# Two-layer graph network on one core: POOL makes three of five fetched tiles, and DVE evicts R whole

### Which function is being tuned?

```python
h = jnp.maximum(_layernorm(x, axis=-1), 0.0)
x = x + ((1.0 + eps) * h + segment_sum(h[src], dst)) @ W + b          # first layer
h = jnp.maximum(_layernorm(x, axis=-1), 0.0)
msg_in = concatenate([h[row], h[col], edge_attr, u[batch[row]]], axis=1)
agg = segment_sum(relu(msg_in @ W1.T + b1), row)                      # second layer
x = x + relu(concatenate([h, agg, u[batch]], axis=1) @ W2.T + b2)
```

### What does the change do?

POOL makes tiles 0, 1 and 2 of the five HE tiles, one turn behind its fetches, and raises a semaphore of its own (he_pooled); DVE makes tiles 3 and 4. TensorE, and POOL before it reuses a slot of XG, wait for both. DVE copies all 1024 columns of R in one instruction, with one semaphore (rt_ready) in place of two; ScalarE copies nothing of R. TensorE waits for the whole of RT ahead of the first product with w0, and ahead of the next turn's first transpose into ps0. The second layer is as it was.

```diff
+BY_POOL = 3
...
             def fast_pool(pool):
+                def pooled_h(t):
+                    q = t % 2
+                    pool.wait_ge(stat_x, t + 1)
+                    if t >= 2:
+                        pool.wait_ge(r_made, t - 1)
+                    for c in range(BY_POOL):
+                        last = nc.gpsimd.tensor_scalar(HE[:, q, c, :], XG[:, t % G_SLOTS, c, :], ST[:, q, 8 + c, 1:2], 0.0,
+                                                       ALU.subtract, ALU.max)
+                    last.then_inc(he_pooled, 1)
+
                 for t in range(NB):
                     pool.wait_ge(pair_in[t % PAIR_SLOTS], 64 * (t // PAIR_SLOTS + 1))
                     if t >= G_SLOTS:
                         pool.wait_ge(he_made, t - G_SLOTS + 1)
+                        pool.wait_ge(he_pooled, t - G_SLOTS + 1)
                     for c in range(TILES):
...
                                             ALU.subtract).then_inc(rel_ready, 1)
+                    if t >= 1:
+                        pooled_h(t - 1)
+                pooled_h(NB - 1)
...
                     dve.wait_ge(stat_x, t + 1)
                     if t >= 2:
                         dve.wait_ge(r_made, t - 1)
-                    for c in range(TILES):
+                    for c in range(BY_POOL, TILES):
...
                         if i >= 1:
                             dve.wait_ge(z_made, i)
-                        nc.vector.tensor_copy(RT[:, HALF:], ps[0][:, HALF:]).then_inc(rt_right, 1)
+                        nc.vector.tensor_copy(RT[:, :], ps[0][:, :]).then_inc(rt_ready, 1)
...
                     if 0 <= i + 1 < NB:
                         normalise(i + 1, 0)
-                    if 0 <= i < NB:
-                        act.wait_ge(r_made, i + 1)
-                        if i >= 1:
-                            act.wait_ge(z_made, i)
-                        nc.scalar.copy(RT[:, 0:HALF], ps[0][:, 0:HALF]).then_inc(rt_left, 1)
                     if 0 <= i + 1 < NB:
                         normalise(i + 1, 1)
...
                         for j in range(CHUNKS):
                             if j % 4 == 0:
                                 pe.wait_ge(h_ready, 2 * i + j // 4 + 1)
-                                if i >= 1:
-                                    pe.wait_ge(rt_right if j else rt_left, i)
+                                if i >= 1 and j == 0:
+                                    pe.wait_ge(rt_ready, i)
...
                     if i < NB:
                         pe.wait_ge(he_made, i + 1)
+                        pe.wait_ge(he_pooled, i + 1)
                         pe.wait_ge(onehot, i + 1)
...
+                        pe.wait_ge(rt_ready, i + 1)
                         for half in range(2):
-                            pe.wait_ge(rt_right if half else rt_left, i + 1)
                             at = slice(half * HALF, (half + 1) * HALF)
                             last = nc.tensor.matmul(ps[1][:, at], w0s[:, :], RT[:, at], start=False, stop=True,
                                                     skip_group_check=True)
                         last.then_inc(z_made, 1)
```

More of the change, by code:

```diff
@@ L300, in gnn_kernel @@
             he_made = sem("he_made")
+            he_pooled = sem("he_pooled")
             onehot = sem("onehot")
@@ L303, in gnn_kernel @@
             r_made = sem("r_made")
-            rt_left = sem("rt_left")
-            rt_right = sem("rt_right")
+            rt_ready = sem("rt_ready")
             z_made = sem("z_made")
@@ L688, in fast_tensor @@
                         last.then_inc(z_made, 1)
-                pe.wait_ge(rt_left, NB)
-                pe.wait_ge(rt_right, NB)
+                pe.wait_ge(rt_ready, NB)
                 pe.wait_ge(x1t_ready, NB)
```

### What did one profiled run look like?

One profiled execution on the slowest core, in us unless ns is written; L12 is line 12 of the kernel. 1 busy time (PEld: TensorE's weight loads), 2 busy tenths in 40 slices (PEclk: granted clock), 3 DMA queues, 4 the chain that ended last, 5 costly groups with the idle time before them and its releaser, 6 DMA issues.

```text
span 1051.8 us, 16834 instructions
## 1 busy us (share of the span) xinstructions
PE 941.2 (89%) x4865; PEld 654.3 (62%) x4865; DVE 552.2 (53%) x1654; ACT 634.3 (60%) x1377; POOL 700.5 (67%) x743
## 2 busy tenths in 40 slices
PE   0389999999999999639999999999999999999997
PEld 0266666666666666426766666666666666667664
DVE  3599999999999999312222232222322232223221
ACT  0389999999999999704444444444434444444443
POOL 1677666666666662077777777777777777777760
PEclk9999999999999999859999999999999999999999
DMA  2568888888888886565777776777778777777772
GB/s 68 125 190 243 254 242 234 250 234 238 250 233 242 238 253 194 160 192 143 207 210 233 229 202 207 234 229 202 209 224 235 212 207 215 241 215 209 211 219 101
DMA packets 259630, 221.83 MB, mean 211 GB/s; under 512 B 66109, under 2 KB 229377, under 8 KB 259538
## 3 DMA queue, kind: packets, MB, share of 16 engines
q1 hardware_dynamic: 237170, 175.14, 56.7%
q0 software_dynamic: 22144, 45.40, 15.3%
q10 hardware_dynamic: 224, 0.20, 0.1%
HBM read 143.59 MB, written 77.07 MB: 210 GB/s over the span
## 4 chain that ended last, share of the span: by engine, by line
POOL 39%; PE 36%; issue 13%; ACT 7%; DMA 2%; DVE 0%; SPq 0%; POOLq 0%; ACTq 0%
POOL YG L444 20%; POOL YS L451 17%; PE ps L673 10%; PE ps L686 9%; ACT X1T L617 5%; PE pw L665 5%; PE ps L681 4%; PE ps L677 2%; POOL XG L432 2%; PE ps L727 2%; PE pw L745 1%; PE ps L722 1%; ACT H L592 1%; DMA YS<-h_scratch,pair_windows 1%; PE pw L773 1%
## 5 line engine op out<-in xcount | busy, mean ns | idle before, releaser
L432 POOL DMA_INDIRECT XG<-in_x_dram,pair_windows x245 | 244.6, 998 | 131.6 <-issue 62.3
L444 POOL DMA_INDIRECT YG<-h_scratch,pair_windows x245 | 234.2, 956 | 118.0 <-issue 74.4
L451 POOL DMA_INDIRECT YS<-h_scratch,pair_windows x196 | 205.0, 1046 | 59.7 <-issue 59.7
L561 DVE TENSOR_TENSOR XR<-ZR,XR 128x1024 f32<-128x1024 f32 x49 | 60.1, 1226 | 289.4 <-DMA XR<-x1t_scratch 259.6
L580 ACT ACTIVATE H<-XD,NMR,RX 128x128 f32<-128x128 f32 x392 | 164.1, 523 | 3.1 <-DVE NMR L487 3.1
L627 ACT ACTIVATE ZR<-ps,c_cols 128x1024 f32<-128x1024 f32 x49 | 54.6, 1114 | 166.5 <-PE ps L732 166.5
L592 ACT ACTIVATE H<-pw,NMR,RX 128x128 f32<-128x128 f32 x392 | 142.0, 474 | 1.1 <-DVE NMR L487 1.1
L673 PE MATMUL ps<-OH,HE 128*128 128x368 f32 (+1 forms) x392 | 125.4, 463 | 0.0
L727 PE MATMUL ps<-OH,M 128*128 128x368 f32 (+1 forms) x392 | 124.0, 459 | 0.0
L727 PEld LDWEIGHTS ps<-OH,M 128*128 128x128 f32 x392 | 74.5, 190 | 55.9 <-issue 23.4
L543 DVE TENSOR_SCALAR OHT<-DB,consts_sb 128x64 f32<-128x64 f32 x98 | 21.8, 273 | 160.2 <-DMA DB<-in_dst_dram 148.9
(11 more groups left out here) (93 smaller groups left out, 1586.6 us busy)
## 6 DMA issues: line engine op xcount, KB each, us to landing
XD<-in_x_dram SPq DMA_DIRECT2D x49, 512.0 KB, 4.4
x1t_scratch<-X1T SPq DMA_DIRECT2D x49, 512.0 KB
h_scratch<-H SPq DMA_DIRECT2D x49, 512.0 KB
YD<-h_scratch SPq DMA_DIRECT2D x49, 512.0 KB, 6.1
XR<-x1t_scratch SPq DMA_DIRECT2D x49, 512.0 KB
out_dram<-XR SPq DMA_DIRECT2D x49, 512.0 KB, 7.0
EA<-in_eaT_dram SPq DMA_DIRECT2D x98, 160.0 KB
XG<-in_x_dram,pair_windows POOLq DMA_INDIRECT x245
```

The lines of the kernel that those rows point to most:

```text
L432: nc.gpsimd.indirect_dma_start(out=XG[:, t % G_SLOTS, c, :], out_offset=None, in_=x, in_offset=bass.IndirectOffsetOnAxis(ap=PW[:, t, c, 0: ...
L444: nc.gpsimd.indirect_dma_start(out=YG[:, t % E_SLOTS, c, :], out_offset=None, in_=h1_dram, in_offset=bass.IndirectOffsetOnAxis(ap=PW[:, t, ...
L451: nc.gpsimd.indirect_dma_start(out=YS[:, t % E_SLOTS, c, :], out_offset=None, in_=h1_dram, in_offset=bass.IndirectOffsetOnAxis(ap=PW[:, t, ...
```

### What were the times without the change?

| | |
|---|---|
| time, median of 3 | 1054.7 us (1051.91 to 1055.79) |
| the profiled execution | 1053.85 us, span 1051.8 us |
| granted TensorE clock, mean | 0.983 |
| TensorE busy (matmul) | 941.2 us, 89% |
| DVE busy | 552.2 us, 53% |
| ScalarE busy | 634.3 us, 60% |
| POOL busy | 700.5 us, 67% |
| DVE busy from 20 to 380 us | 338.50 of 360.00 us |
| TensorE busy from 20 to 380 us | 320.68 of 360.00 us |
| ScalarE, POOL busy from 20 to 380 us | 318.57 us, 241.23 us |

### Faster or slower?

New time over old: 1.0401, so slower.

| | before | after |
|---|---|---|
| time, median | 1053.4 us (1051.91 to 1055.79, 4 runs) | 1096.0 us (1094.73 to 1098.28, 4 runs) |
| ratio | | 1.0401, 95% interval 1.0378 to 1.0423 |
| one turn of the first layer, mean over 48 | 8.00 us | 8.81 us |
| one turn in the steady part, 150 to 380 us | 7.99 us | 8.72 us |
| POOL busy, whole span | 700.5 us | 805.7 us |

The change made the kernel 42.5 us slower. A turn is read from the starts of the copies of R: 49.6 to 433.8 us before, 49.9 to 472.7 us after, over 48. So 38.6 us lie between the first and the last turn of the first layer. TensorE ran at the full granted clock (1.00) in the stretch from 150 to 380 us in both.

What follows compares the result with a forecast made beforehand. The prediction took the first layer's chain of waits, TensorE almost throughout, as the bound. R's handover, 0.42 us longer in each of 49 turns, adds 20.6 us, other changes being mostly off the chain: 1075 us, range 1066 to 1087.

Steps and rivals of the forecast that it cites:

- The longer handover of R: First layer, R's copy from PSUM by DVE alone: about 1.23 us, L686 starts 0.42 us later each turn, 20.6 us in all.
- the prediction's sum: First layer: 49 turns, each 0.42 us longer, give 20.6 us more and a forecast of 1075 us.
- POOL's tiles fit: POOL, first layer: three tiles at an estimated 0.3 to 0.5 us fit its idle 1.46 us, 1.88 in the longer turn.
- the case named: Slow side, POOL in the first layer: tiles over 0.6 us would add 10 us or more; no separate chance given.
- DVE's full queue as the true limit: First layer: DVE's queue sets the spacing; 0.10 us off each turn, some 5 us, for 1050 us; no separate chance given.

### Why was the prediction wrong: three tiles did not fit on POOL?

The measured outcome is 1096.0 us against 1053.4 us, 42.5 us slower. The prediction was 1075 us with an upper end of 1087: the direction was right, and the loss was about twice the forecast.

**The main cause: POOL's queue.** POOL fetches the rows of x and, after the change, also makes three of five tiles of HE (mean subtracted, clamped at zero) in each turn. In the first layer its turn is then five fetches with their gaps (6.2 us), the small subtraction rel (0.24), three tiles (2.10) and 0.17 us before the next fetch, together 8.7 us, and the steady turn from copy to copy of R measured 8.72 us, against 7.99 before. The fetched rows then land late. In one turn read, DVE waited 1.20 us for them, its statistics released ScalarE's deviations (SD) late, X1T stood behind SD in ScalarE's queue, and TensorE waited 0.80 us for X1T. With two tiles on POOL in place of three the kernel took 1075.6 us, with four it took 1126.0 us. With three tiles and R evicted in halves as before it took 1090.8 us, so the tiles made alone cost 38 us.

**The longer handover of R, 0.42 us a turn: right.** The prediction extended DVE's 0.69 us for 512 columns to 1.23 us for 1024, and had the product with w0 start 0.42 us later. The copy took 1.23 us and TensorE waited 0.44 us in the turn read. With R evicted whole and all tiles left on DVE, the turn was 8.40 us and the kernel took 1073.2 us, for which the prediction's sum gives 1075.

**POOL's tiles fit: the step that failed.** The prediction gave POOL 1.46 us of idle time in a turn, 1.88 us in the longer one, and put a tile at 0.3 to 0.5 us, from 0.26 us for 5 columns. The idle time was right: with R evicted whole and all tiles on DVE, POOL was idle for 1.86 us in a turn. The tile was mis-sized: 0.70 us (702 ns at least, 704 at the median of 147). The gap of 0.17 us behind the tiles was left out. Three tiles and this gap need 2.27 us, 0.39 us over what there was, and 49 x 0.39 = 19 us on top of 1075 is 1094 us, against 1096.0 measured. That this comes so close is in part luck: the steady turn grew from 8.40 to 8.72 us, 0.32 and not 0.39, and the rest lies at the start, where the first turn took 10.60 us, and behind the first layer. The prediction named the case (a tile over 0.6 us adds 10 us or more), but its range ended 12 us above the forecast, which with the gap counted is a tile of (1.88 + 12 / 49 - 0.17) / 3 = 0.65 us; 10 us is a tile of 0.64. The trace had no row for a wide elementwise instruction on POOL, and an estimate without one, with 0.1 us a tile between it and the case named, needed a range that held the far side.

The Trainium skill has a rule on this. GPSIMD Engine Reference, "4.1 Engine selection", advises VectorE for an elementwise tile, and says of GpSimd that an instruction with one input runs at roughly line rate. Here the two engines made the same kind of tile with one tensor input: DVE's five took 1.07 us, 0.21 each, and POOL's three 2.10 us, 0.70 each. The advice agrees with the runs; the line rate does not describe POOL's tile of 128 columns, and the measurement decides.

**The two costs do not add.** The whole eviction alone cost 20 us, the tiles alone 38 us, both together 42.5 us. The turn is the longer of two loops, 8.40 us through the handover and 8.72 us through POOL's queue. When the handover was made short again beside three tiles, TensorE's wait for RT went and its wait for X1T grew from 13.7 to 26.8 us in the 230 us read. The steady turn was then 8.70 us, and of the 5.4 us between the two profiled executions 4.1 lie behind the last copy of R, where nothing was changed: in the first layer the whole eviction costs nearly nothing beside three tiles.

**DVE's full queue as the true limit: wrong.** This was the strongest way to the other side: DVE's queue sets the turn, it loses 0.10 us of work, and the time falls to 1050 us. DVE's busy time was 225.65 us of 230 before, 7.84 us in each turn of 7.99, and 205.90 us after, 7.81 in each of 8.72: it hardly fell per turn, and the kernel got slower, with DVE waiting 18.0 us of the 230 for fetched rows. The floor of the turn is the handover. With the whole eviction the shortest turn from copy to copy is 8.37 or 8.38 us, whether DVE makes five, three, two or one of the tiles; with R in halves and two tiles on DVE it is 7.76 us. The kernel with the whole eviction and all tiles on DVE does not show this by itself, as DVE was busy 227.17 of 230 us in it; with two tiles moved to POOL the turn stayed at 8.40 us.

**A loop of latencies through the slots: ruled out.** The turn could also have been set by the round of a fetched tile, from fetch over landing, statistics and HE to its freed slot. With a fourth slot for the fetched tiles, and all else as in the change, the kernel took 1097.2 us, and with three slots POOL waited at most 3.7 us of 230 for DVE's HE.

**What stays open.** Of the 43.3 us between the two profiled executions, 38.6 are in the turns between the first and the last copy of R. Some 4 us lie after the last copy (618.0 us to the end before, 622.4 us after), though the second layer's instructions are the same; the profiles of the other kernels have 617.3 to 621.6 us there. Why was not tested. With tiles on POOL the first turn, from the first to the second copy of R, is long: 10.60 us after the change against 8.78 before, and 12.35 us with two tiles on POOL. In the latter DVE waited 3.04 us for fetched rows; with R evicted whole and no tile on POOL the first turn took 8.39 us. Why it is longer with two tiles than with three was not looked into.

### What carries over to other kernels?

Before work is moved to an idle engine, write its queue down for one turn, gaps of issue included, and compare it with the loop that sets the turn: here 6.2 + 0.24 us of fetching left 1.86 us in a turn of 8.40, room for two tiles of 0.70 us and not for three. A price taken from a much smaller instruction says little (0.26 us at 5 columns, 0.70 at 128); where the fit hangs on it, measure the instruction at its size, or let the range hold the case in which it does not fit. An engine that fetches ahead does not look critical while it has slack, but once its queue is the longest of all, the lateness comes out elsewhere, here as TensorE's wait for ScalarE.

### What did the runs show of the hardware?

- Subtractions with a clamp of 128x128 float32 took 0.70 us each on POOL (three in 2.10 us) and 0.21 us each on DVE (five in 1.07 us; one by itself lasts 0.28 us at the median, and they overlap). On POOL 5 columns (a subtraction alone) took 0.24 to 0.26 us, 64 columns 0.49 us at least and 0.57 us at the median, and 128 columns 0.70 us.
- A fetch of 128 rows by indirect DMA occupied POOL for 0.94 to 1.14 us in the changed kernel, with 0.30 us to the next, so five took 6.2 us of a turn.
- The 64-column instruction varied from 488 to 871 ns, and the 128-column one from 702 to 963 ns. With three tiles on POOL the mean from 150 to 380 us was 0.71 us; with two, which in the turn shown begin 0.06 us behind DVE's own, it was 0.79 us. What beside them lengthened them was not isolated. The Trainium skill, SBUF — State Buffer, "Who interferes with whom", states that a tensor_scalar of DVE, if its operands allow, can enter a mode that takes the port pair it shares with GpSimd, and that whichever of the two issues first then has the pair for the whole instruction while the other blocks. No run here shows that this is what lengthened them.
